# An accumulating DMA forms x + beta, in place of an addition on GpSimd

**Profiler page.** How to read it: one execution, slowest core, us unless ns; L and a number is a source line. 1 busy time by engine, 2 the same in 40 slices (tenths; PEclk the granted TensorE clock), 3 DMA queues, 4 the chain that set the end, 5 groups by cost and what they waited for, 6 DMA issues and landing times.

```text
span 1375.3 us, 19299 instructions
## 1 busy us (share of the span) xinstructions
PE 1243.9 (90%) x5920; PEld 630.3 (46%) x5920; DVE 988.5 (72%) x1915; ACT 684.8 (50%) x1384; POOL 368.5 (27%) x790
## 2 busy tenths in 40 slices
PE   3997039998999989999999999999999999999998
PEld 2885025444444445444554444444444444445443
DVE  2677938988688968988489848884798478854332
ACT  2663046345753467445753466346633664366332
POOL 2001033133433044133423143304411341234101
PEclk9999559999999999999999999999999999999999
DMA  8973033000520014000410031002300130010000
GB/s 260 284 245 123 0 116 116 20 27 24 170 84 31 0 53 147 16 31 23 151 43 31 8 122 56 31 1 68 116 23 8 53 123 23 15 41 21 16 16 31
DMA packets 48467, 95.21 MB, mean 69 GB/s; under 512 B 8448, under 2 KB 25088, under 8 KB 47376
## 3 DMA queue, kind: packets, MB, share of 16 engines
q1 hardware_dynamic: 48400, 94.42, 20.8%
HBM read 69.21 MB, written 25.19 MB: 69 GB/s over the span
## 4 chain that ended last, share of the span: by engine, by line
PE 32%; DVE 32%; issue 16%; ACT 11%; POOL 7%; DVEq 0%; DMA 0%; SPq 0%; ACTq 0%; POOLq 0%
DVE s_chan L869 9%; DVE h_f L1076 6%; PE ps_down L541 5%; PE ps_down L542 5%; PE ps_gate L524 3%; PE ps_gate L525 3%; PE ps_up L525 3%; PE ps_up L524 3%; DVE low L869 3%; DVE hid L1082 3%; DVE h_mem L869 2%; PE ps_down L574 2%; ACT hid L761 2%; ACT junk L673 2%; DVE l L869 2%
## 5 line engine op out<-in xcount | busy, mean ns | idle before, releaser
L541 PE MATMUL ps_down<-w,hid 128*128 128x512 f16 x768 | 292.9, 381 | 4.9 <-DVE z L1094 4.9
L524 PE MATMUL ps_gate<-x_hi,w 128*128 128x512 f16 x768 | 292.2, 380 | 5.0 <-ACT h_f L757 2.6
L524 PE MATMUL ps_up<-x_hi,w 128*128 128x512 f16 x768 | 291.1, 379 | 3.7 <-DVE h_f L1076 3.7
L542 PE MATMUL ps_down<-w,hid 128*128 128x512 f16 x768 | 292.8, 381 | 0.0
L525 PE MATMUL ps_gate<-x_lo,w 128*128 128x512 f16 x768 | 291.9, 380 | 0.0
L525 PE MATMUL ps_up<-x_lo,w 128*128 128x512 f16 x768 | 291.1, 379 | 0.0
L761 ACT ACTIVATE hid<-h_f 128x512 f16<-128x512 f32 x192 | 120.8, 629 | 241.4 <-DVE h_f L1076 241.4
L1076 DVE SCALAR_TENSOR_TENSOR h_f<-ps_up,h_f 128x512 f32<-128x512 f32 x192 | 131.6, 685 | 114.7 <-ACT h_f L757 86.3
L1082 DVE TENSOR_TENSOR hid<-h_f,hid 128x512 f16<-128x512 f32 x192 | 138.8, 723 | 58.1 <-ACT hid L761 57.3
L524 PEld LDWEIGHTS ps_up<-x_hi,w 128*128 128x128 f16 x768 | 75.2, 98 | 97.1 <-DVE h_f L1076 7.1
L541 PEld LDWEIGHTS ps_down<-w,hid 128*128 128x128 f16 x768 | 75.5, 98 | 93.2 <-DVE z L1094 8.4
(11 more groups left out here) (108 smaller groups left out, 1802.1 us busy)
## 6 DMA issues: line engine op xcount, KB each, us to landing
xa<-x_chan SPq DMA_DIRECT2D x32, 515.0 KB, 5.7
xb<-x_chan SPq DMA_DIRECT2D x8, 2060.0 KB, 9.0
xt<-x_tok SPq DMA_DIRECT2D x64, 256.0 KB, 2.7
out<-z SPq DMA_DIRECT2D x64, 256.0 KB, 2.0
hid<-weights SPq DMA_DIRECT2D x12, 768.0 KB, 7.1
q_in<-q_scratch SPq DMA_DIRECT2D x8, 518.0 KB, 8.6
h_in<-h_scratch SPq DMA_DIRECT2D x8, 518.0 KB, 9.5
h_scratch<-h SPq DMA_DIRECT2D x8, 512.0 KB, 10.0
```

Source lines behind the costliest of these rows:

```text
L524: pe.matmul(ps_gu[k % 2][g][:, :], w, x1_hi[:, b, c, :], start=(c == 0), stop=False)
L541: pe.matmul(ps_d[t % 2][:, :], h_hi[:, k, t * P:(t + 1) * P], w, start=(k == 0), stop=False)
L542: mm = pe.matmul(ps_d[t % 2][:, :], h_lo[:, k, t * P:(t + 1) * P], w, start=False, stop=(k == NH - 1))
```

**Old kernel.**

| | before |
|---|---|
| median of the runs | 1376.99 us |
| the profiled execution | 1377.12 us, span 1375.3 us |
| TensorE (PE) busy | 1243.9 us, 90% |
| VectorE (DVE) busy | 988.5 us, 72% |
| ScalarE (ACT) busy | 684.8 us, 50% |
| GpSimd (POOL) busy | 368.5 us, 27% |
| GpSimd's additions of beta, 64 | 89.2 us |
| DMA queue of SyncE | 94.42 MB, 20.8% of 16 engines |

**Reference program.**

```python
def layer_norm(x, gamma, beta):
    mu = jnp.mean(x, axis=-1, keepdims=True)
    var = jnp.mean(jnp.square(x - mu), axis=-1, keepdims=True)
    return (x - mu) * lax.rsqrt(var + LN_EPS) * gamma + beta
...
    return layer_norm(x + low, norm_gamma, norm_beta)      # the mixer's own norm
...
x = _layernorm(x + mixer(x, ...), axis=-1)                 # residual x plus gamma*(...) + beta
x = _layernorm(x + ffn(x, w_gate, w_up, w_down), axis=-1)  # silu(gate) * up, then down
```

**Patch.** SyncE now loads the broadcast beta (128 x 512) from DRAM into the buffer of `xt`. GpSimd then waits for that load and issues a DMA of the 128 rows of x into the same buffer, with addition at the destination. VectorE waits for the semaphore of that DMA where it waited for GpSimd's addition. The tile that held beta in SBUF, and its load, are gone, so the count of constants falls from 128 to 112 on three engines.

```diff
             def load_xt(j, t):
-                sp.dma_start(xt[:, t % 4, :], x_tok[bass.ds(j * TOK + t * P, P), :]).then_inc(ld_xt[t % 4], 16)
+                sp.dma_start(xt[:, t % 4, :], beta).then_inc(ld_beta[t % 4], 16)
...
             def xbeta(j, batch, t):
 
-                pool.wait_ge(ld_xt[t % 4], 16 * (2 * j + t // 4 + 1))
-                nc.gpsimd.tensor_tensor(xt[:, t % 4, :], xt[:, t % 4, :], beta_b[:, :], ALU.add
-                                        ).then_inc(x_beta, 1)
+                hold(pool, ld_beta[t % 4], 16 * (2 * j + t // 4 + 1))
+                nc.gpsimd.dma_start(xt[:, t % 4, :], x_tok[bass.ds(j * TOK + t * P, P), :], accum_op=ALU.add
+                                    ).then_inc(ld_xt[t % 4], 16)
...
                 dve.wait_ge(s_centred, s + 1)
-                dve.wait_ge(x_beta, s + 1)
+                dve.wait_ge(ld_xt[t % 4], 16 * (2 * j + t // 4 + 1))
                 dve.wait_ge(rstd1, s + 1)
                 V.scalar_tensor_tensor(out=x1[:, t, :], in0=x1[:, t, :], scalar=rs1[:, t, 4:5],
                                        in1=xt[:, t % 4, :], op0=ALU.mult, op1=ALU.add,
```

More of the change, by code:

```diff
@@ L143, in mixer_ffn @@
         gamma_b = sb("gamma_b", [P, C])
-        beta_b = sb("beta_b", [P, C])
         edge_sb = sb("edge_sb", [P, 2 * ITERS])
@@ L204, in mixer_ffn @@
         ld_xt = [sem(f"ld_xt{n}") for n in range(4)]
+        ld_beta = [sem(f"ld_beta{n}") for n in range(4)]
         st_q, st_h2 = sem("st_q"), sem("st_h2")
@@ L224, in mixer_ffn @@
                                                         sem("s_squares"), sem("s_centred"))
-        var1, rstd1, x_beta = sem("var1"), sem("rstd1"), sem("x_beta")
+        var1, rstd1 = sem("var1"), sem("rstd1")
         r_ready, nmean2, r_squares, var2, rstd2, shift2 = (sem("r_ready"), sem("nmean2"), sem("r_squares"),
@@ L383, in _ @@
                              (mask[:, :], block_mask), (head_of[:, :, :], head_mask),
-                             (spread[:, :, :], head_spread), (gamma_b[:, :], gamma), (beta_b[:, :], beta)):
+                             (spread[:, :, :], head_spread), (gamma_b[:, :], gamma)):
                 sp.dma_start(dst, src).then_inc(ld_const, 16)
@@ L588, in h_conv @@
                 mm.then_inc(h_conv_ready, 1)
-            pe.wait_ge(ld_const, 128)
+            pe.wait_ge(ld_const, 112)
             pe.wait_ge(diag_ready, 16)
@@ L782, in _ @@
             pool.wait_ge(set_pool, 2)
-            pool.wait_ge(ld_const, 128)
+            pool.wait_ge(ld_const, 112)
             for n in range(16):
@@ L855, in _ @@
             V.memset(z_sum[:], 0.0).then_inc(z_done, 2)
-            dve.wait_ge(ld_const, 128)
+            dve.wait_ge(ld_const, 112)
             for dst, a, b in ((S12, S0 + 1, S0 + 2), (S01, S0, S0 + 1), (S23, S0 + 2, S0 + 3),
```

**Forecast.** TensorE was taken to bound the late iterations, with VectorE nearly full too about iteration 1. With 3 to 6 us back and 4 to 8 us lost, the net was 1 us slower: 1378 us, range 1369 to 1391.

**Outcome.** New time over old: 0.9952, so close to no change.

The kernel after takes 1370.61 us, the median of five runs (1368.12 to 1371.73), against 1376.94 us before (1376.5 to 1377.54): a ratio of 0.9952, with a 95% interval of 0.9938 to 0.9967. It is faster by about 6.3 us, where 1378 us was forecast.

What follows compares the result with a forecast made beforehand.

Steps and rivals of the forecast that it cites:

- GpSimd's additions lengthen VectorE's operations with two inputs: Line 1011 on VectorE: 744 ns at the median, up to 1652 ns, the long ones beside a GpSimd addition.
- ample room: Start of an iteration: tiles 0 to 3, 6 and 7 have time enough for their DMA to land before use.
- The terms of the sum in the iterations: 3 to 6 us back in iterations 0 to 2, against 4 to 8 us lost over all eight iterations.
- VectorE's freedom: Iterations 0 to 2: up to 0.9 us for each of a few additions on VectorE's path, 3 to 6 us back.
- TensorE's being busy for 138.91 of 142 us: Late iterations: TensorE sets the time there, with VectorE busy only 106.11 us.
- the waits for tiles 4 and 5: All eight iterations: now and then 1 to 2 us of waiting, about half felt by TensorE, 4 to 8 us lost.
- estimate of 4 to 6 us to land: Each tile's adding DMA: 4 to 6 us from issue to landing, as it reads its destination; a plain load takes 2.7 us.
- their net: Whole kernel: gain and loss in the iterations nearly cancel, leaving 1 us slower, within the noise of the argument.
- The other side: Whole kernel: transfers land in time and all freed VectorE time counts, 1371 us; faster by over 0.2% had chance 0.27.

**Why the prediction was wrong.**

**The main cause.** The net gain of 6.3 us is made before the first iteration, in the first mix (the mixer's work for the first tokens, when no FFN runs yet), by four of the 64 additions. There VectorE's chain sets the time, and GpSimd's additions of tiles 0 to 3 (5.79 us together) held up VectorE's operations one after the other: those up to the reciprocal of the attention's denominator took 9.06 us beside them and 4.87 us without. The kernel before with only these four additions cut took 1370.3 us against 1376.62; the kernel after with only these four put back took 1376.06. Their DMAs cost nothing visible there: issued from 118 us on, they are first read at 171.5 us. The other 60 additions cost 11.0 us as well (1365.62 us with them alone cut), but in the iterations the DMAs in their place cost as much.

**Four on VectorE, the rest on TensorE.** VectorE reached the reciprocal 4.1 us earlier (119.64 for 123.72 us). From there to the first step of the last synthesis level (135.18 us before, 128.49 after) another 2.6 us went, on TensorE: before, it had waited 4.52 us for the reciprocal, its granted clock fell to 0.50 (1.2 GHz), and eight matmuls took 3.58 us; after, it kept 2.4 GHz and they took 1.99. That share is read from the rows of the traces; no run changed the clock alone.

**The step that failed.** The prediction saw rightly that GpSimd's additions lengthen VectorE's operations with two inputs. It looked for them in the iterations alone, took the first four tiles of an iteration as having ample room, which their landing had, and never asked what their additions did to VectorE in the stage without the FFN. It priced the first mix at nothing; it was worth 6.6 us.

**The terms of the sum in the iterations.** It put 3 to 6 us back in iterations 0 to 2 from VectorE's freedom and nothing from the later ones. With the 60 additions of the iterations cut and no DMA in their place, iterations 0 to 2 were 7.0 us shorter and the later ones 4.4 us, so TensorE's being busy for 138.91 of 142 us there didn't shield them. These 11.4 us are nearly twice the term's upper bound; they are themselves an upper bound on VectorE's part, since that cut frees GpSimd as well. It put 4 to 8 us of loss on the waits for tiles 4 and 5, whose DMA is issued shortly before VectorE reads the sum. The tile 4 wait was found where it was forecast, 4.40 us at the head of iteration 4, where a 2 MB load and two smaller ones meet it, and with tile 5 in five more iterations VectorE waited 12 us in all (in the last iteration, without these loads, not at all); its estimate of 4 to 6 us to land was right too (5.4 us at the median). But the DMA's whole price in the iterations, against the kernel without these additions, was 11.7 us (3.5 and 8.2). Both terms were too small by similar amounts, and their net, 0.2 us for a forecast of 1, was right only because they cancel.

**What the DMA's price is made of.** With tiles 4 and 5 issued earlier, at the end of the iteration before, VectorE's waits for them went and the kernel took 1368.81 us, which is not clear of noise against the kernel after; in the trace the issues then delayed the norms at the end of the iteration, where TensorE had a new wait of 1.5 to 1.7 us in seven of the eight. So VectorE's 12 us of waiting are not what the 11.7 us consist of one for one, and the 0.92 us issue on GpSimd, as the chain in the trace reads, has a price of its own where it is waited for; how the 11.7 us divide was not measured.

**The other side.** The prediction's way to a faster kernel gave 1371 us, close to the measured time, by another path: transfers in time and all of VectorE's freedom in the iterations. The transfers were not in time, and the iterations gave no net gain; that this figure came out is luck.

**What GpSimd blocks.** The long instances in the trace are VectorE's operations with two inputs in SBUF (line 1011, up to 1652 ns for 744; all seven above 1 us lie beside an addition) and, in the first mix, the clamp of line 1040 (2.63 us for 0.51, two of them). The multiply by line 1076, which reads one input from PSUM, took 693 ns at most, with 33 of its instances beside an addition. The Trainium skill's page "SBUF — State Buffer" says, under "Who interferes with whom", that a VectorE instruction with two SBUF inputs contends with a GpSimd instruction that reads SBUF, one with at most one SBUF input does not unless it runs in a two-port mode, and that the loser waits for the whole instruction. The trace agrees for lines 1011 and 1076; the clamp has one input, and no view here shows whether it ran in such a mode. A DMA issue on GpSimd, 918 ns at the median, held up nothing of the kind: line 1011 took 759 ns at most beside or without one.

**What to carry to other kernels.**

Price an engine's side work stage by stage, the stages before and after the main loop first: here four additions before the loop cost 6.3 us, 1.6 each, and 60 in the loop 11.0 us, 0.2 each. Where one engine's chain sets the time, what lengthens it is paid in full, and a TensorE that had to wait (4.52 us here) may come back at half its clock. Moving an elementwise operation from GpSimd to a DMA frees VectorE, but its result arrives later: look for the tile with the shortest time from issue to use, and for the large load that is issued between, and count the issue itself in the chain of the engine that makes it. When two terms are said to cancel, each needs a price of its own.

**What the runs showed of the hardware.**

The DMA that adds costs about twice a plain transfer's engine time. In the trace of the kernel after, its packets of 2 KB took 178 ns at the median, those of SyncE's queue 84 ns. As a whole, 16.78 MB took 7.7% of 16 engines' span of 1368.9 us, which is 159 GB/s over the 16, where SyncE's queue before, with its mix of sizes, moved 94.42 MB in 20.8% of 1375.3 us, 330 GB/s. The DMA that adds landed 5.4 us after its issue at the median, a plain load of the same 256 KB from SyncE after 2.7 us.

The Trainium skill's page "DMA: Bandwidth & Descriptors" gives, under "Anatomy of one DMA — SWDGE (gpsimd) path", a fit of 2.0 us plus the bytes at 436 GB/s for a DMA issued by GpSimd, which would be an estimate of 2.6 us here. The trace does not agree for this DMA: it took 5.4 us, with the addition and among other transfers. No run here issues a plain DMA from GpSimd, so which of these makes the difference stays open.
